# The value products of an attention slot, one transposed item later in TensorE's order

### What is the reference?

```python
def attention(q, k, v, mask):
    scores = jnp.einsum('bhqd,bhkd->bhqk', q, k) / jnp.sqrt(jnp.float32(HD))
    scores = scores * mask - 10000.0 * (1.0 - mask)
    probs = jax.nn.softmax(scores, axis=-1)
    return jnp.einsum('bhqk,bhkd->bhqd', probs, v)
```

### What does the change do?

In TensorE's order of a slot, the call that issues the value products of slot s-2 moves from directly behind the scores to behind the first transposed item and the first quarter of linear work. The other engines' programs, the semaphores they wait for and the order of the items in the PSUM banks stay as they are. The value products in `turn_over` stay where they were.

```diff
                 scores(u, s)
-                if not (u in OPENS and s < 2):
-                    values(quad - 2)
                 for g in range(G):
                     if not opening:
                         item_turn(G * (quad - 1) + g)
                     linear(u, s, g)
+                    if g == 0 and not (u in OPENS and s < 2):
+                        values(quad - 2)
                     if g == 1 and amid:
                         tile_turn(amid)
```

### Where does the old version spend its time?

How to read it: one execution, slowest core, us unless ns; L and a number is a source line. 1 busy time by engine, 2 the same in 40 slices (tenths; PEclk the granted TensorE clock), 3 DMA queues, 4 the chain that set the end, 5 groups by cost and what they waited for, 6 DMA issues and landing times.

```text
span 2368.6 us, 44136 instructions
## 1 busy us (share of the span) xinstructions
PE 2156.4 (91%) x16897; PEld 1612.5 (68%) x16897; DVE 1295.2 (55%) x2433; ACT 1490.6 (63%) x3396; POOL 781.6 (33%) x729
## 2 busy tenths in 40 slices
PE   5899999989899999879987999999999979998899
PEld 3566666666666666658776887667676747777787
DVE  4777787887878787853332324454545453233231
ACT  4877778887877778862332325888878884233331
POOL 3312121171423223344454325140404154345430
PEclk9999999999999999989998999999999999999999
DMA  4001011021111111212123114010101031132211
GB/s 156 10 1 55 1 35 48 22 70 49 64 41 46 41 46 46 80 42 89 54 72 111 58 70 168 6 51 19 56 19 56 27 96 45 64 106 89 72 58 49
DMA packets 73719, 135.55 MB, mean 57 GB/s; under 512 B 8252, under 2 KB 8872, under 8 KB 73512
## 3 DMA queue, kind: packets, MB, share of 16 engines
q1 hardware_dynamic: 71784, 129.59, 16.5%
q10 hardware_dynamic: 1728, 3.15, 0.4%
HBM read 103.34 MB, written 29.36 MB: 56 GB/s over the span
## 4 chain that ended last, share of the span: by engine, by line
PE 59%; ACT 17%; DVE 8%; POOL 7%; issue 7%; DMA 1%; SPq 0%; ACTq 0%; POOLq 0%; DVEq 0%
PE psum L731 13%; PE psum L732 12%; PE psum L733 12%; PE psum L834 9%; ACT probs L1189 8%; PE psum L872 5%; PE psum L857 5%; ACT pT L1183 4%; DVE probs L998 3%; POOL xin L592 3%; ACT xin L1158 3%; DVE probs L1020 2%; PE psum L826 2%; POOL res L614 1%; PE psum L842 1%
## 5 line engine op out<-in xcount | busy, mean ns | idle before, releaser
L1183 ACT ACTIVATE pT<-psum 128x512 f32<-128x512 f32 x768 | 453.4, 593 | 215.8 <-PE psum L834 214.7
L1189 ACT ACTIVATE probs<-probs,rowmin 128x512 f32<-128x512 f32 x768 | 549.4, 718 | 45.4 <-DVE rowmin L1020 44.4
L834 PE MATMUL psum<-ident,probs 128*128 128x128 f32 x3072 | 471.6, 277 | 31.3 <-ACT xin L1158 29.4
L834 PEld LDWEIGHTS psum<-ident,probs 128*128 128x128 f32 x3072 | 361.3, 141 | 147.9 <-issue 87.2
L998 DVE SCALAR_TENSOR_TENSOR probs<-psum,mask 128x2048 f32<-128x2048 f32 x128 | 293.1, 2290 | 133.1 <-PE psum L857 133.1
L1020 DVE CUSTOM_DVE_ANT_0 probs<-probs,maskadd 128x512 f32<-128x512 f32 x512 | 359.4, 750 | 3.3
L1224 ACT ACTIVATE probs<-psum,vecs 128x512 f32<-128x512 f32 x128 | 88.3, 690 | 413.9 <-PE psum L733 413.8
L872 PEld LDWEIGHTS psum<-pT,v_sb 128*32 128x32 f32 x6144 | 158.9, 110 | 204.8 <-ACT pT L1183 146.0
L606 POOL COPY rspread<-rinv 128x512 f32<-128x512 f32 x48 | 40.1, 835 | 672.5 <-DVE rinv L1029 672.5
L872 PE MATMUL psum<-pT,v_sb 128*32 128x128 f32 x6144 | 210.4, 278 | 54.4 <-ACT pT L1183 54.3
L1047 DVE TENSOR_TENSOR hT_lo<-probs,hT_hi 128x512 fp32r<-128x512 f32 x128 | 94.5, 739 | 279.8 <-ACT hT_hi L1231 279.4
(11 more groups left out here) (78 smaller groups left out, 3747.9 us busy)
## 6 DMA issues: line engine op xcount, KB each, us to landing
resid<-res SPq DMA_DIRECT2D x96, 256.0 KB, 2.0
xin<-resid SPq DMA_DIRECT2D x96, 256.0 KB, 3.3
res<-resid SPq DMA_DIRECT2D x96, 256.0 KB, 4.7
xin<-in_ctx SPq DMA_DIRECT2D x32, 256.0 KB, 4.4
w_raw<-in_L_xattn_w SPq DMA_DIRECT2D x32, 256.0 KB, 3.9
xin<-in_x SPq DMA_DIRECT2D x16, 256.0 KB, 4.2
res<-in_x SPq DMA_DIRECT2D x16, 256.0 KB, 4.4
mask<-in_mask_Bx1xSxS_ff SPq DMA_DIRECT2D x16, 256.0 KB, 2.6
```

The source lines that it names most:

```text
L834: end = nc.tensor.transpose(dst[:, kt * P:(kt + 1) * P], probs[:, n % PROBS, kt * P:(kt + 1) * P], ident[:, :])
L1183: nc.scalar.activation(pT[:, n % G, :, :].rearrange("p k q -> p (k q)"), psum[:, TRANS + e % 2, :], ACT.Copy)\
L1189: nc.scalar.activation(probs[:, n % PROBS, :], probs[:, n % PROBS, :], ACT.Exp, bias=rowmin[:, c:c + 1], scale=-1.0, accum_out=rowsum[:, c ...
```

### What were the times without the change?

| what | before |
|---|---|
| median of 3 runs | 2372.2 us (2370.07 to 2375.2) |
| the profiled execution | 2370.36 us |
| its span in the trace | 2368.6 us |
| granted TensorE clock, mean | 0.985 |
| TensorE matmul (PE) busy | 2156.4 us (91%) |
| ScalarE (ACT) busy | 1490.6 us (63%) |
| VectorE (DVE) busy | 1295.2 us (55%) |
| GpSimd (POOL) busy | 781.6 us (33%) |

### What was predicted before the run?

The prediction took TensorE to bound the attention slots. It summed 40 us of wait removed, less 7 us returning and 17 us for tiling, to a 16 us gain: 2356 us, range 2334 to 2380.

### Faster or slower?

The kernel now needs 3.9% more time.

| what | before | after |
|---|---|---|
| median | 2371.39 us (2370.07 to 2375.2, 4 runs) | 2464.01 us (2462.91 to 2465.46, 4 runs) |
| ratio, after to before | | 1.0388 (95% interval 1.037 to 1.0406) |
| span of the profiled execution | 2368.6 us | 2462.6 us |
| granted TensorE clock, mean | 0.985 | 0.983 |
| TensorE matmul busy | 2156.4 us | 2207.1 us |

The account below looks back on a forecast made before the run.

Parts of the forecast that it names:

- The wait ahead of the values: TensorE's wait before the value products for ScalarE's fourth copy of the slot before: 54.3 us over 66 slots, 40 counted removed.
- The 5 to 8 us that were said to return: Part of the removed waiting, expected to reappear before tiles and reciprocals, where ScalarE is late as well.
- An item and a quarter of linear work: Work put ahead of the values in a slot, 1.13 to 1.2 us, said to cover most of the 0.82 us mean wait.
- The first copy's gate: ScalarE's first item copy must wait for the values to free its buffer, 1.0 us after the item; it idled 0.61 us before.
- copies two to four: ScalarE's later item copies in a slot, claimed to keep their times because the second copy's item has not moved.
- One more change of tiling: TensorE changes tiling four times a slot, not three: an estimated 0.09 us in 188 slots, 17 us.
- scores to transposes: New TensorE pair in a slot, said to replace scores to values and values to transposes in kind, priced at nothing.
- The way to the slower side: ScalarE sets the pace of slots that waited; 54 us return before later items, tiling cost remains: 2389 us; slower 0.23.

### Why was the prediction wrong?

Forecast: 2356 us, in a range of 2334 to 2380. Measured: 2464.01 against 2371.39 us, a ratio of 1.0388. The main cause of the loss is a wait that the prediction did not look for. In every slot that has a single projection job, it accumulates in the same PSUM bank. Its first matmul must wait until ScalarE has evicted the q, k or v job of the slot before. In the old order the values, 1.01 us, stood between the scores and that matmul, and the eviction ended 0.24 us ahead of it in the second slot of the fifth attention body (550.90 against 551.14). In the new order the matmul comes before the values, waits for the eviction, and holds the values and ScalarE's copies behind them. The waits for evictions rose from 6.8 to 100.3 us. The eviction did not become later within its slot, on average 2.57 us behind the scores before and 2.38 us after; what changed is that the matmul asks for the bank 1.01 us sooner. The runs show this: with the values moved only behind the first item, and still ahead of the linear work, the kernel took 2376.58 us, within 0.3% of the kernel before; with them moved only behind the linear quarter it took 2532.29 us; and with the eviction 0.8 to 0.9 us earlier on average, in both orders, the whole change cost 5.4 us instead of 92.6 (2395.61 against 2390.22).

Point by point:

- **The wait ahead of the values goes.** Right: it fell from 54.3 to 8.5 us, 46 us, where 40 were forecast. The 5 to 8 us that were said to return before the transposes of input tiles and reciprocals did not: the tiles' waits for ScalarE's copies fell from 14.6 to 8.8 us, the reciprocals' from 11.3 to 10.8 us. The waits of the probability items for the same copies rose from 1.7 to 5.2 us.
- **An item and a quarter of linear work cover that wait in 1.13 to 1.2 us.** This is the step that failed. The wait was covered, but the step took the linear work as free to start right behind the item, so the sum has no term for the waits of that work itself, and they came to 93.5 us more than before. What a piece of work covers counts only if the piece itself waits for nothing in its new place, and this one needs a bank that ScalarE frees late in the same stretch.
- **The first copy's gate is harmless, and copies two to four keep their times, since their items have not moved.** The gate is harmless: with the values behind the item alone, a slot with no wait took 6.96 us against 6.77. But the copies did not keep their times: the values and the second item stand behind a linear matmul that now waits, and are late with it. In the second slot of the fifth attention body ScalarE idled 2.23 us before its first copy, where it had idled 0.52.
- **One more change of tiling costs 0.09 us in 188 slots, 17 us.** Mis-sized. In slots whose job is an output projection, and the job before one too, VectorE adds up the bank and no ScalarE eviction holds it. There the new order takes 6.91 us against 6.77: 0.14 to 0.15 us, or about 28 us. From a linear matmul to the values it takes 0.32 us, where it takes 0.24 to transposes: 0.08 us, near the forecast 0.09; scores to transposes was priced at nothing. But a linear matmul starts 0.41 us behind transposes that follow a change of tiling and 0.35 us behind others, and the new order has two such sets of transposes in a slot, behind the scores and behind the values, where the old had one: 0.06 us more. The Trainium skill, TensorEngine Tiling (Array Packing), section Key Properties, says that changing the tiling mode drains the engine. The trace agrees in that one more change has a price, these 0.14 to 0.15 us.
- **The way to the slower side.** Named as ScalarE setting the pace, with the 54 us back in front of later items, 2389 us. They did not come back; the loss is in waits for evictions, which had been 6.8 us.

The sum, with what was measured: in the 174 slots that have both a transposed item and linear work, the first linear matmul starts later than 0.41 us behind the first transposes by 19 us in total before and 132 us after, 112 us more. That is more than the 93.5 us of listed waits, as the profile's idle time leaves out the modelled tail of the transposes (in the second slot of the fifth attention body the matmul was 0.78 us late and 0.54 were listed). Then 112 - 46 + 28 = 94 us, against 92.6 measured. How these shares interact was not measured, so the close agreement may be in part luck.

An output-projection slot of the kernel after, start to start 6.91 us (612.97 - 606.06), with four changes of tiling and no wait:

```profile
606.06 1.14 PE L857 MATMUL psum<-k,q 32*128 32x512 f32 x8
607.13 0.66 PE L834 MATMUL psum<-ident,probs 128*128 128x128 f32 x4
607.54 0.48 PE L731 MATMUL psum<-w_hi,ctxT_hi 128*128 128x512 f32 x1
...
608.08 0.39 PE L733 MATMUL psum<-w_hi,ctxT_lo 128*128 128x512 f32 x1
608.40 1.08 PE L872 MATMUL psum<-pT,v_sb 128*32 128x128 f32 x32
...
612.97 1.14 PE L857 MATMUL psum<-k,q 32*128 32x512 f32 x8
```

### What carries over to other kernels?

Before work is moved forward to cover a wait, list every wait of the work that moves forward, those too that cost nothing in its old place, and read from the timeline how long before its start each was met: a margin of 0.24 us does not survive the loss of a block of 1.01 us ahead of it. Such a wait is not paid once: the linear work needed a bank that ScalarE had to evict in 132 of the 192 slots, and it started late in 127 of them, where 41 had been late before. A new order is best tried as its parts: here one part cost 0.2% and the other 6.8%.

### What did the runs show of the hardware?

Where the values stand makes a small difference to what the extra change of tiling costs: a slot without a wait takes 6.91 us with them behind the linear matmuls and 6.96 us with them between the transposes and the linear matmuls, against 6.77 us in the old order of three changes.
